# Two transformer layers on one core: weight loads, scaling, a weight split and the narrow gate and router products are placed differently

## What was changed

- The loads of `w2` (`expert_loads`) are issued by the sync engine inside layer 0's attention, not at the end of the tokenising stage.
- `normalise` scales on ScalarE (one activation for each tile, with the bias `-mean * rstd`, called `shift`); in three of the four calls (`shared`) the last two or three tiles of most groups are scaled on VectorE. The last group of six is cut into two groups of three. ScalarE alternates the scaling of tile t with the copy of tile t-2.
- The rows of `h` are loaded again at the end of the experts' block, before the barrier.
- The split of the first `w1` moves from the end of the routing to the start of the experts.
- `w_red` and `router_w` are padded to 32 columns and become stationary; the 120 transposed tokens of a tile move. A product is then 32 rows by 120 tokens; four tiles stand above one another in 128 partitions, so that 22 tiles fill six blocks. The gate's logits are made from the blocks directly, in six products for three, without the transposes and the copy of before. The router's blocks are copied to SBUF, transposed back and read by two additions of the bias for one.

```diff
@@ tokenise, sync
-                for dst, src in m.expert_loads:
-                    sp.dma_start(dst, src).then_inc(m.expert_in, 16)
@@ attend0
+            @block.sync
+            def _(sp):
+                for dst, src in m.expert_loads:
+                    sp.dma_start(dst, src).then_inc(m.expert_in, 16)
@@
+NORM_GROUPS = (range(0, 5), range(5, 11), range(11, 16), range(16, 19), range(19, 22))
+BLOCKS, LAST = (NT + 3) // 4, 32 * (NT % 4)
@@ normalise
+        on_vector = [t for ts in NORM_GROUPS for t in (ts[3:] if len(ts) > 3 else ts[2:])] if shared else []
+        on_scalar = [t for t in range(NT) if t not in on_vector]
...
                 def statistics(g):
...
+                    for i, t in enumerate(NORM_GROUPS[g]):
+                        if source is not None:
                             source(dve, t, h_ready)
                             dve.wait_ge(h_ready, t + 1)
+                        elif t in loaded_at:
+                            dve.wait_ge(m.h_in[loaded_at[t]], 16 * loads)
                         dve.bn_stats(st[:, t, :], m.h[:, t, :]).then_inc(st_done, 1)
+                        if i == 1 and g >= 1:
+                            invert(g - 1)
...
-                def scale(g):
+                def invert(g):
...
                     dve.reciprocal(rstd[:, a:b], std[:, a:b]).then_inc(rstd_done, 1)
                     dve.wait_ge(rstd_done, g + 1)
-                    for t in GROUPS[g]:
-                        dve.tensor_scalar(m.xn[:, t, :], m.h[:, t, :], mv[:, t, 0:1], rstd[:, t:t + 1],
-                                          ALU.subtract, ALU.mult).then_inc(xn_ready, 1)
+                    dve.scalar_tensor_tensor(shift[:, a:b], mv[:, a:b, 0], -1.0, rstd[:, a:b], ALU.mult, ALU.mult)\
+                       .then_inc(shift_done, 1)
+                    for t in NORM_GROUPS[g]:
+                        if t in on_vector:
+                            dve.tensor_scalar(m.xn[:, t, :], m.h[:, t, :], mv[:, t, 0:1], rstd[:, t:t + 1],
+                                              ALU.subtract, ALU.mult).then_inc(xn_vector, 1)
...
+                def scale(t):
+                    act.activation(m.xn[:, t, :], m.h[:, t, :], ACT.Identity, bias=shift[:, t:t + 1], scale=rstd[:, t:t + 1])\
+                       .then_inc(xn_scalar, 1)
...
+                for g in range(last_group + 1):
+                    act.wait_ge(shift_done, g + 1)
+                    for t in NORM_GROUPS[g]:
+                        if t in on_scalar:
+                            scale(t)
+                        if t >= 2:
+                            keep(t - 2)
+                    if g < last_group:
+                        deviation(g + 1)
+                keep(NT - 2)
+                keep(NT - 1)
@@ new helpers
+def turned_products(pe, m, t, w):
+    b, g = t // 4, t % 4
+    for c in range(DK):
+        pe.matmul(m.ps[32 * g:32 * g + 32, RB + b // 4, b % 4 * TP:(b % 4 + 1) * TP], w[:, c, :],
+                  m.xT[:, c, t * TP:(t + 1) * TP], start=(c == 0), stop=(c == DK - 1))
+
+def keep_products(act, m, out, done):
+    act.copy(out[:, 0:4], m.ps[:, RB, 0:4 * TP].rearrange("p (b t) -> p b t", b=4)).then_inc(done, 1)
+    act.copy(out[:, 4], m.ps[:, RB + 1, 0:TP])
+    act.copy(out[0:LAST, 5], m.ps[0:LAST, RB + 1, TP:2 * TP]).then_inc(done, 1)
@@ project0_and_norm, use_pe (norm_and_router1 likewise with m.rw)
-            pe.matmul(ps[0:TP, RB, t * GD:(t + 1) * GD], m.xT[:, c, t * TP:(t + 1) * TP], m.w_red[:, c, :],
-                      start=(c == 0), stop=(c == DK - 1))
+        turned_products(pe, m, t, m.w_red)
@@ combine0_and_norm, on_sync
-        for g, ts in enumerate(GROUPS):
-            sp.dma_start(m.h[:, ts.start:ts.stop], h_t[:, ts.start:ts.stop]).then_inc(m.h_in[g], 16)
@@ experts0, sync
+                for n in range(2):
+                    sp.wait_ge(y_out[n], 8 * SLOT_TILES)
+                h_t = m.h0[0:TOK].rearrange("(t p) d -> p t d", p=TP)
+                for g, ts in enumerate(GROUPS):
+                    sp.dma_start(m.h[:, ts.start:ts.stop], h_t[:, ts.start:ts.stop]).then_inc(m.h_in[g], 16)
@@ route0, tensor
-                for g, n in groups:
-                    last = pe.transpose(ps[0:n * GD, 1, g * TP:(g + 1) * TP], red[:, g * 128:g * 128 + n * GD],
-                                        m.ident[0:TP, 0:TP])
-                last.then_inc(red_ps, 1)
...
+                for b in range(BLOCKS):
+                    pe.wait_ge(red_sb, b // 4 + 1)
+                    rows = LAST if b == BLOCKS - 1 else 128
+                    last = pe.matmul(ps[0:TP, 2, b * 4 * E:b * 4 * E + rows // 32 * E], redT[0:rows, b, :],
+                                     wgd[0:rows].rearrange("p g e -> p (g e)")[:, 0:rows // 32 * E], start=True, stop=True)
@@ route0, scalar
-                act.copy(red[:], ps[0:TP, RB, 0:NT * GD]).then_inc(red_sb, 1)
-                act.wait_ge(red_ps, 1)
-                act.copy(redT[:], ps[:, 1, 0:3 * TP].rearrange("p (g t) -> p g t", g=3)).then_inc(red_sb, 1)
+                keep_products(act, m, redT, red_sb)
...
-                split_w1_high(act, m, 0, 1)
@@ route0, vector
-                split_w1_low(dve, m, 0, 0)
@@ experts0, scalar and vector
+                split_w1_high(act, m, 0, 1)
                 split_w1_high(act, m, 1, 1)
...
+                split_w1_low(dve, m, 0, 0)
                 turned_x(0, 1)
@@ scores1
+                for b in range(BLOCKS):
+                    pe.wait_ge(rows_sb, b // 4 + 1)
+                    rows = LAST if b == BLOCKS - 1 else 128
+                    last = pe.transpose(ps[0:TP, b // 4, b % 4 * 128:b % 4 * 128 + rows], rowsT[0:rows, b, :],
+                                        m.ident[0:rows, 0:rows])
...
+                keep_products(act, m, rowsT, rows_sb)
...
-                dve.tensor_tensor(z[:], ps[0:TP, RB, 0:NT * E].rearrange("p (t e) -> p t e", e=E),
-                                  m.rb[:].unsqueeze(1).to_broadcast([TP, NT, E]), ALU.add).then_inc(step, 1)
+                for k, ts in enumerate((slice(0, 16), slice(16, NT))):
+                    n = ts.stop - ts.start
+                    dve.wait_ge(rows_ps, k + 1)
+                    last = dve.tensor_tensor(z[:, ts], ps[0:TP, k, 0:n * 32].rearrange("p (t w) -> p t w", w=32)[:, :, 0:E],
+                                             m.rb[:].unsqueeze(1).to_broadcast([TP, n, E]), ALU.add)
+                last.then_inc(step, 1)
```

More of the change, by code:

```diff
@@ L279, in _, with normalise @@
                 norm_tokens(1)
-def normalise(nc, sem, m, tag, source=None, source_pe=None, use_pe=None, on_sync=None, loads=1):
+def normalise(nc, sem, m, tag, source=None, source_pe=None, use_pe=None, on_sync=None, loads=1, shared=False):
     with ExitStack() as ctx:
@@ L296, in normalise, with wait_scaled @@
         rstd = sb("rstd", [TP, NT])
+        shift = sb("shift", [TP, NT])
         eps = sb("eps", [TP, 1])
-        eps_set, h_ready, st_done, mv_done, std_done, rstd_done, xn_ready, xp_ready, xT_ready = (
-            sem(n + tag) for n in ("eps_set", "h", "st", "mv", "std", "rstd", "xn", "xp", "xT"))
+        eps_set, h_ready, st_done, mv_done, std_done, rstd_done, shift_done, xn_scalar, xn_vector, xp_ready, xT_ready = (
+            sem(n + tag) for n in ("eps_set", "h", "st", "mv", "std", "rstd", "shift", "xn_scalar", "xn_vector", "xp", "xT"))
         ps = m.ps
         XB, BANKS = 2, 4
-        last_group = len(GROUPS) - 1
+        last_group = len(NORM_GROUPS) - 1
+        on_vector = [t for ts in NORM_GROUPS for t in (ts[3:] if len(ts) > 3 else ts[2:])] if shared else []
+        on_scalar = [t for t in range(NT) if t not in on_vector]
+        def wait_scaled(eng, t):
+            n = sum(a <= t for a in on_vector)
+            eng.wait_ge(xn_scalar, t + 1 - n)
+            if n:
+                eng.wait_ge(xn_vector, n)
+        loaded_at = {ts.start: g for g, ts in enumerate(GROUPS)}
         with nc.Block() as block:
@@ L314, in statistics @@
                 def statistics(g):
[L315 to L318 removed]
+                    for i, t in enumerate(NORM_GROUPS[g]):
+                        if source is not None:
                             source(dve, t, h_ready)
[L320 to L321 removed]
                             dve.wait_ge(h_ready, t + 1)
+                        elif t in loaded_at:
+                            dve.wait_ge(m.h_in[loaded_at[t]], 16 * loads)
                         dve.bn_stats(st[:, t, :], m.h[:, t, :]).then_inc(st_done, 1)
[L324 removed]
+                        if i == 1 and g >= 1:
+                            invert(g - 1)
+                    for t in NORM_GROUPS[g]:
                         dve.wait_ge(st_done, t + 1)
                         dve.bn_aggr(mv[:, t, :], st[:, t, :]).then_inc(mv_done, 1)
[L328 to L329 removed]
+                def invert(g):
+                    a, b = NORM_GROUPS[g].start, NORM_GROUPS[g].stop
                     dve.wait_ge(std_done, g + 1)
@@ L332, in scale @@
```

(90 more changed lines are left out.)

25 lines of the change are left out of this document (12 added, 13 removed).

## What the kernel has to compute

```python
h = tokenise(x, txt)                                   # two layer norms and a 768 x 256 product
h = h + attention0(layernorm(h))                       # 16 heads, latent keys and values, softmax over heads
h = h + moe0(layernorm(h))                             # one expert of 8 for each token
h = h + attention1(layernorm(h))                       # one head, causal, gelu-like weights
h = h + moe1(layernorm(h))                             # each of 8 experts takes its 512 best tokens

# moe0: the gate's narrow product
red = x @ w_red                                        # 256 -> 16
logits = red @ (wg / max(norm(wg), 1e-4)).T            # 16 -> 8
# moe1: the router's narrow product
scores = softmax(xf @ router_w + router_b)             # 256 -> 8
```

## Where the time went without the edit

| | |
|---|---|
| three runs, median (lowest to highest) | 1113.51 us (1108.91 to 1113.87) |
| the profiled execution's own time / its span | 1123.99 us / 1122.2 us |
| busy: TensorE / its weight loads / VectorE / ScalarE / GpSimd | 80% / 68% / 63% / 48% / 22% |
| mean granted TensorE clock | 0.849 of full speed |

### Profiler output for the unedited kernel

The page is one execution under the profiler, slowest core; times in us unless marked ns, Lnnn a source line. Parts: engine busy times, 40 slices in busy tenths (PEclk is TensorE's granted clock), DMA queues, the critical chain, the costliest instruction groups (busy, mean ns, idle before and its releaser), DMA issues. The chain is left out here.

```text
span 1122.2 us, 19114 instructions
## 1 busy us (share of the span) xinstructions
PE 899.3 (80%) x6262; PEld 768.7 (68%) x6263; DVE 710.9 (63%) x1688; ACT 540.5 (48%) x1375; POOL 247.2 (22%) x246
## 2 busy tenths in 40 slices
PE   3704999999999775499999991879975239999996
PEld 2403888888888565388888880666664128899985
DVE  4608588888888554467776653555464756667662
ACT  0004688998899322355556641421122036665462
POOL 1300111101110000133333320034201043444532
PEclk9956799999999885699999996785555559999999
DMA  8283000000000134455556635400044014554521
GB/s 244 60 249 110 1 2 1 0 0 0 0 0 0 34 97 113 163 166 174 182 187 187 179 69 114 164 19 1 1 97 145 0 52 106 153 162 113 123 29 19
DMA packets 69181, 98.55 MB, mean 88 GB/s; under 512 B 12530, under 2 KB 56706, under 8 KB 68834
## 3 DMA queue, kind: packets, MB, share of 16 engines
q1 hardware_dynamic: 57618, 82.13, 23.9%
q0 software_dynamic: 11520, 15.88, 7.8%
HBM read 78.35 MB, written 21.87 MB: 89 GB/s over the span
## 5 line engine op out<-in xcount | busy, mean ns | idle before, releaser
L689 ACT ACTIVATE probs<-psum,neg_max 128x165 f32<-128x165 f32 x384 | 139.6, 483 | 25.6 <-DVE neg_max L592 24.9
L592 DVE TENSOR_REDUCE neg_max<-psum 128x3 f32<-128x495 f32 x128 | 85.4, 668 | 43.5 <-PE psum L479 41.8
L354 PE MATMUL psum<-ident,xn 120*128 120x120 f32 x176 | 44.1, 398 | 83.2 <-DVE xn L334 83.2
L1268 PE MATMUL psum<-w,e_hT 128*128 x448 | 101.4, 379 | 1.1 <-ACT e_hT L1305 1.1
L1983 PE MATMUL psum<-e_xT,e_w_parts 128*128 128x512 f32 x384 | 92.5, 400 | 2.1 <-DVE e_xT L2050 2.1
L1305 ACT ACTIVATE e_hT<-psum,b1T 128x128 f32<-128x128 f32 x224 | 61.0, 384 | 68.7 <-PE psum L1258 68.6
L354 PEld LDWEIGHTS psum<-ident,xn 120*128 120x128 f32 x176 | 34.4, 237 | 87.0 <-DVE xn L334 86.6
L1996 PE MATMUL psum<-e_w_parts,e_hT_high 128*128 128x256 f32 x512 | 93.9, 284 | 0.0
L1268 PEld LDWEIGHTS psum<-w,e_hT 128*128 128x128 f32 x448 | 83.0, 190 | 11.5 <-issue 1.3
L1250 PE MATMUL psum<-w_split,e_xT 128*128 128x512 f32 x336 | 86.4, 407 | 3.5 <-DVE w_split L957 2.4
L1983 PEld LDWEIGHTS psum<-e_xT,e_w_parts 128*128 128x128 f32 x384 | 72.8, 191 | 19.6 <-issue 2.5
(11 more groups left out here) (275 smaller groups left out, 2019.7 us busy)
## 6 DMA issues: line engine op xcount, KB each, us to landing
w_raw<-in_w SPq DMA_DIRECT2D x28, 1024.0 KB, 4.9
expert_w<-in_w SPq DMA_DIRECT2D x16, 1024.0 KB, 7.5
w<-in_w SPq DMA_DIRECT2D x8, 1024.0 KB, 12.1
h<-h SPq DMA_DIRECT2D x6, 720.0 KB, 8.5
h<-h SPq DMA_DIRECT2D x6, 600.0 KB, 5.6
normed_rows<-xn SPq DMA_DIRECT2D x4, 720.0 KB, 9.4
out<-h SPq DMA_DIRECT2D x1, 2640.0 KB, 15.6
normed_rows<-xn SPq DMA_DIRECT2D x4, 600.0 KB, 8.5
```

The source lines that it names most:

```text
L354: last = pe.transpose(ps[:, XB + t % BANKS, c * TP:(c + 1) * TP], m.xn[:, t, c * 128:(c + 1) * 128], m.ident[0:TP, 0:TP])
L592: dve.tensor_reduce(nmax[:, u % 4, :], ps[:, ST + u % 4, 0:3 * SEQ] .rearrange("p (s t) -> p s t", s=3), AX.X, ALU.max, negate=True)\
L689: x = act.activation(p[:, u % 4, :, s], ps[:, ST + u % 4, s * SEQ:(s + 1) * SEQ], ACT.Exp, bias=nmax[:, u % 4, s:s + 1])
L1268: last = pe.matmul(ps[:, YB + n, 0:D], hT[:, c, :], w2f[:, bass.ds(e * (FK * D) + c * D, D)], start=(c == 0), stop=(c == FK - 1))
```

## Expected

No single engine was taken to bound the kernel where the change acts; order and latency were. Terms 23.4 + 7 + 1 + 3 + 1.5 + 1 = 37 us took 1113.5 to 1077 us, range 1064 to 1091.

## Timing with the edit

Change in run time: -2.9%.

The changed kernel took 1080.49 us (median of 4 runs, 1075.96 to 1084.06) beside 1113.69 us before (1108.91 to 1113.92): a ratio of 0.971, 95% interval 0.966 to 0.976. The forecast was 1077 us. Executions of one kernel differ by up to 2.4%, the longer ones at a lower granted clock, and a ratio to the kernel before uses only those of its runs that lie within 1.5% of its fastest.

A forecast was written before the change was run, and what follows sets the result against it.

The forecast's parts named there:

- the largest term: End of tokenising: with w2's eight loads issued inside layer 0's attention, the first normalisation starts some 23 us earlier (23.4 us).
- strongest way to end slower: Layer 0's attention: w2's traffic slows its 270 us by 16%, costing 43 us, giving 1120 us; any slower end 0.02.
- The normalisation behind layer 0's attention: ScalarE scaling tile by tile removes two gaps of about 3 us and starts transposes some 2 us earlier: about 7 us.
- the other two normalisations: 1 us: The normalisations not counted in the other terms: 1 us saved together.
- The turned narrow products: Gate and router products: four 120-column weight loads (0.61 us) traded for four moving passes; 1 us saved, nothing in layer 1.
- the split moved out of the routing overlaps the barrier: 1.5 us: Between routing and layer 0's experts: the split of the first w1, moved, overlaps the barrier and saves 1.5 us.
- The rows of `h`, asked for before the barrier behind layer 0's experts: After layer 0's experts: requested before the barrier, the load hides behind it, at the price of its issue: 3 us saved.

## Afterwards

### Why the prediction was right, and where its terms missed

The time was forecast as 1077 us and measured as 1080.5; the largest term was right. Of the smaller ones some missed in size and three in sign, and that their sum came out near is luck: the misses went both ways and partly cancelled.

The main cause of the 33.2 us is that the sync engine no longer issues the eight 1 MB loads of w2 at the end of the tokenising stage. Every engine waits there until that issue is through: before, it took 23.41 us and VectorE idled for 27.99 us. With these loads alone put back the kernel took 1105.27 us, 24.8 us over the changed kernel's 1080.49 (20.9 us between the two profiled executions). The forecast had said 23.4 us.

The forecast's strongest way to end slower was that this traffic would slow layer 0's attention. It took 273.7 us before, 273.2 us with the loads under it, and 273.1 us in the changed kernel with the loads moved out again: no cost.

The normalisation behind layer 0's attention was to win 7 us from the scaling on ScalarE. It won more: with the layer norms put back as they were, and all else as in the changed kernel, it took 51.2 us instead of 41.0. TensorE is busy for 41 us in either and idled for the other ten, 8.8 us of it in three waits of 2.5 to 3.4 us for VectorE's scaling at the edges of the groups. The mechanism was right, the term mis-sized: it counted two gaps of about 3 us and some 2 us at the start, rounded to 7. The granted clock of this stage, 0.78 in the profile before and 0.94 after, is not what these ten us hang on: with the old scaling it stood at 0.95 and the stage stayed long. The higher clock goes with the remaining 3.2 us, from 54.4 to 51.2, in which only the products differ and TensorE's busy time falls from 43.8 to 40.9 us; as the profile before is of an execution 10 us over that kernel's median, what these 3.2 us are worth at the median isn't shown.

The step "the other two normalisations: 1 us" failed. The first takes 20.1 instead of 18.6 us and the third 21.9 instead of 20.3; with the old layer norms they fell back to 18.7 and 19.9. There is no product in them for TensorE to be late with. A reading from the trace, not tested apart from the fifth group and the shared tiles: ScalarE, which now scales and copies in turn, waits for the shift at each of five groups, 2.4 us in all in the first. All four layer norms together were worth 6.5 us: undone, the kernel took 1086.99 us. The runs of the two kernels overlap, but the stages say the same: 10.2 us won behind layer 0's attention, 1.5 and 2.0 us lost in the first and third, nothing in front of layer 1's experts.

The turned narrow products were to save 1 us in layer 0 and nothing in layer 1. Their net is nothing, but by another way: with the old products the kernel took 1078.82 us, 1.7 us less and inside the spread. In layer 0 the turned form costs 2.6 us, as a tile takes 1.75 us instead of 1.44 at the higher clock, and 0.8 us more in the routing, where six products stand for three. In front of layer 1's experts it gains 3.2 us, scores included. There TensorE's granted clock is 0.50 to 0.54 with the old products and 0.83 with the turned ones, whichever engine scales; the gain is laid to the clock, as at the higher clock the turned form is the dearer one. The forecast priced the exchange, four loads of 0.61 us for four passes, as if the loads stood on the path; in the trace the first of them begins 0.38 us before the matmuls ahead of it end, while the turned form's begins 0.07 us before, for a reason that stays open. The Trainium skill, "TensorE: Matmul & The Clock Gate", section "LDWEIGHTS (loading the stationary operand)", says that such a load is paid by its columns. The trace agrees in direction: four loads of 120 columns took 0.61 us, four of 32 columns 0.34 us.

The step "the split moved out of the routing overlaps the barrier: 1.5 us" failed in sign. The end of the routing was not set by the split but by GpSimd: its drain, the record that closes an engine's program in a block, ends last, at 424.24 us in the changed kernel, and the block is left some 5.2 us after GpSimd's last gather is issued. With the split put back, the split was done at 422.87 us and GpSimd at 423.94, so the split had stood under that wait. Moved into the experts' start it stands in the open: the first product comes 4.32 us after the first transposition, with the split put back 1.70 us. It cost 2.6 us.

The rows of `h`, asked for before the barrier behind layer 0's experts, were to win 3 us; the stretch shrank from 15.5 to 9.5 us. Of the 6.0 us 4.7 are the wait for the rows (5.6 to 0.9 us from the block's start), and 1.3 an earlier end of the block: the next stage now starts 7.1 us after the last scatter is issued, before 8.3. The forecast charged the 2.9 us of issue in full and took the block's end as fixed. But GpSimd no longer waits for the scatters to land before it closes its program (the sync engine does): its drain ends 4.5 us after the last scatter's issue and not 6.8, beside the requests, which end 0.8 us behind it. So only about 1.1 us, to the end of the sync engine's own drain, stand on the path. This is read from the two traces; the move was not undone on its own.

An estimate of the whole from these medians and stage times is 24.8 + 6.5 - 1.7 + 6.0 - 2.6 = 33.0 us, beside 33.2 us measured. That it meets so closely is chance: the medians carry some us of spread, and the scaling and the products act on one another in layer 0, so that parts undone one by one need not add up.

### What to carry to other kernels

Loads that a later stage needs don't belong at the end of a block whose end every engine awaits: look at how long the issuing queue is occupied, not at when the data is needed. Before work is moved out of a block to shorten it, find which engine reaches the block's end last; work under that wait is free where it stands. A matrix load that overlaps its neighbours has little price that a swap of operands could save, and the swap can change the clock: read the period from tile to tile, at the clock that the stage is granted, with the other changes in place.

### What the runs showed of the hardware

- The granted clock of the normalisation in front of layer 1's experts was 0.54 and 0.50 of full speed with the tokens stationary and 8 columns moving, TensorE busy for 24.4 to 24.7 of 29 to 30 us, and 0.83 in both kernels with 120 columns moving, TensorE busy for 20.2 to 20.4 of 26 us. In layer 0, where each tile also has a projection that moves 256 columns, the swap went with little change of the clock beside the scaling on ScalarE (0.90 to 0.94) and with much beside the scaling on VectorE (0.78 to 0.95).
- The issue of eight 1 MB loads occupied the sync queue for 23.4 and 23.7 us in the tokenising stage and 19.3 us under the attention. In the first case the first request took 0.5 us and each of the other seven 2.9 to 4.7 us. The attention took 273.2 us with these 8 MB beside its first tenth and 273.1 us without.
- The routing's block, whose last instructions on GpSimd are indirect loads, was left 5.1 to 5.3 us after the last of them was issued, in three kernels, with the split of `w1` in it or not; GpSimd's drain was the last to end. Behind the experts' last scatter GpSimd's drain ended 4.5 us after its issue.
